# A hybrid layer's attention with its tokens in the order own block, other block: two centring matrices, and the other block masked by two constant rows

## The chip, the cores and the metric

One Trainium2 chip, all 8 of its cores, each running the same program on its own inputs without talking to the others. Four batches of 1024 tokens are spread over eight cores: two cores share a batch, both compute the recurrent part and the first expert stage for all its 1024 tokens, and each then computes attention and the second expert stage for its own 512, in four blocks of 128 tokens. Core s of a pair (s is 0 or 1) owns every second block, beginning with block s. The metric is the device time of one execution in microseconds, that of the slowest core.

## The reference, cut to what matters

```python
x = x + attn_a(layernorm(x))        # RWKV: time mix, channel mix
x = x + ffn(layernorm(x))           # 8 experts, top 2 of them
x = x + attn_b(layernorm(x))        # the part that changes
x = x + ffn(layernorm(x))

# attn_b, 16 heads of 8, N = 1024 tokens, C = 128
xn = (x - mu) * rsqrt(var + 1e-5) * gamma + beta
q, k, v = (heads(xn @ W.T + b) for W, b in ((Wq, bq), (Wk, bk), (Wv, bv)))
attn = einsum('bhnd,bhmd->bhnm', q, k) * scale + rel
attn = where(triu(ones((N, N)), k=1), -inf, attn)   # causal
out = einsum('bhnm,bhmd->bhnd', softmax(attn), v) @ Wo.T + bo
```

## The kernel before, in words

Everything is kept with the 128 channels on the partitions and the tokens along the free dimension. All five engines run hand-ordered lists. In the first half of the program the order is written out with due times (`woven`); in the expert stages a loop over steps, with dictionaries (`between`) that name what is slipped in after which step; in attention one list of events (`numbered`, L1059 to L1084) that every engine walks through in the same order, each taking its own kind. Each wait is on a semaphore named in the code.

**Expert stage f1** has 16 steps (two token halves of 512 by eight experts). A step on TensorE is six z matmuls (L774 to L776), one that spreads the gates (L785), four of L859 and L860 and two of L867; ScalarE does L796 and L816, VectorE L807 (gate) and L834 (the low part `gated_lo`). Between the steps stands the entry into attention for the first 512 tokens, X's first half: the norm `ln4` (centre L254 after step 9's z, variance L265, then ScalarE, VectorE L292 and ScalarE's affine L299), the own tokens (`dve_own`, L1130), the keys (`pe_keys` L1157, `act_keys` L1161, `dve_keys` L1167 to L1172) and the queries (`pe_queries` L1176, `act_queries`, `dve_queries`).

**Norm.** `Norm.pe_centre` (L247) multiplies a chunk by the matrix I - 1/C in one fp32 matmul of 512 columns; VectorE multiplies the centred chunk, still in PSUM, by the inverse root, and ScalarE applies gamma and beta into `H`.

**Own tokens.** A core needs queries only for its own blocks, but the program is the same on both cores. So `blend` (L1122) computes, for every pair of blocks, own[0] x even block + own[1] x odd block with two VectorE instructions (L1125, L1127), where `own` is (1, 0) or (0, 1) by core, into `HO`; queries are made from `HO`. `pool_own_x` (L1140) does the same with X for the residual.

**Attention.** Queries and keys are split in three bf16 parts, so a score is one bf16 matmul whose contraction holds 48 rows of query and key parts, 60 rows of relative bias, and 2 rows that subtract the row maxima (`MAX0`, `ROWS` = 110). SyncE and GpSimd lay these rows out with DMAs into `QL`, `QU` (queries) and `KK` (keys): key rows from a constant (`sp_attention_early`, L1096), bias rows (L1106, L1109), key parts (L1227), query parts (L1238), maxima (L1259). First come the **pieces** (L1286): scores without the maxima rows, 512 keys wide, whose maxima VectorE takes (L1361 with the mask added, L1364 without), through a ring of three PSUM banks that VectorE frees. Then the **score blocks** (L1312) are computed transposed, keys on partitions, 256 or 128 queries wide, and exponentiated by ScalarE (L1438) into what the value matmuls (L1330) read. The list puts pieces of later groups between score blocks of earlier ones; a group is a half of the own tokens by four heads, eight groups in all.

**The mask.** In token order a pair of key blocks holds the core's own block and the other core's block, and which is which depends on the core. For s = 0 the own block is masked as a triangle and the other entirely; for s = 1 the other is not masked and the own is a triangle. So each score block of the diagonal pair gets a second matmul (L1316), the identity by one of the two mask blocks of `mask_t`, which adds 0 or -1e30:

```python
masked = kb >= 4 * half
m = e.matmul(ps[:, c0:c0 + n], KK[0:ROWS, ...], query_columns(...)[0:ROWS], start=True, stop=not masked, ...)
if masked:
    m = e.matmul(ps[:, c0:c0 + P], at_col["ident16"], at_col["mask_t"][:, (kb % 2) * P:(kb % 2 + 1) * P],
                 start=False, stop=True, skip_group_check=True)
```

Of the kernel before, what the change touches and what calls it, by code (L numbers as in the profile page):

```python
# [17 lines left out]
ALU = mybir.AluOpType  # L18
# [3 lines left out]
P = 128  # L22
CORES = 8
B, T, C = 4, 1024, 128
PER_BATCH = CORES // B
NOWN = T // PER_BATCH
SLOTS = NOWN // P
# [14 lines left out]
REL0 = QK_ROWS  # L42
MAX0 = REL0 + 3 * SW
MAX_PARTS = 2
# [23 lines left out]
def packs_of_scores(half):  # L68
# [18 lines left out]
    "f": [("gate", E), ("b1", E * HB), ("order", E), ("b2rep", P), ("b2_at", 2)],  # L87
    "at": [("wqkv", 3 * P), ("wo", P), ("mask", CH), ("own", 2)],
    "rel": [("rel", NH * S), ("grid_own", NOWN)],
    "bits": [("ident16", P), ("mask_t", 2 * P), ("pick_e", E)],  # L90
}
# [5 lines left out]
def build(nc, x, w, out):  # L97
    with ExitStack() as ctx:
# [99 lines left out]
        def chunk(t, q):  # L198
            return t[:, q * CH:(q + 1) * CH]
# [13 lines left out]
        class Norm:  # L213
# [6 lines left out]
            def __init__(self, tag, n, src, dst, src_ready, banks, twice=False, affine=None, keep=None,  # L220
                         bank_free=None, after=None, bufs=None, width=TC, var_banks=None):
# [25 lines left out]
            def pe_centre(self, e, c):  # L247
                self.src_ready(e, c)
                before = [k for k in range(c) if self.banks[k] == self.banks[c]]
                if before:  # L250
                    e.wait_ge(self.normed, self.base + before[-1] + 1)
                elif self.bank_free:
                    self.bank_free(e, c)
                e.matmul(self.cent_ps(c), at_col["centre"], self.src(c), start=True, stop=True,  # L254
                         skip_group_check=True).then_inc(self.centred, 1)
# [739 lines left out]
        def cut_work(n, dt=F32):  # L995
# [22 lines left out]

        a_names = ("own_h", "own_x", "k_mm", "k_hi", "k_split", "q_mm", "q_f32", "q_split", "vs", "prep", "v_mm", "q0_ld", "q_ld", "q1_ld", "q2_ld",
                   "k_ld", "u_ld", "rel_ld", "key_rows", "ready", "free", "n3", "n3c", "mxt", "scores", "exps", "pv",  # L1020
# [10 lines left out]
        last_unit = [max(n for n, (v, _, _) in enumerate(UNITS) if v == u) for u in range(len(GROUPS))]  # L1031
        entry = {0: [("norm", 1), ("own", 1)], 2: [("keys", 1)], 4: [("queries", 1)], 6: [("values", 0)], 9: [("values", 1)],
                 13: [("bias", 0)]}
# [62 lines left out]
        def sp_attention_early(e):  # L1096

            ln3.wait_normed(e, NT)
            e.wait_ge(w_split, NWP)
            keys = KK[REL0:REL0 + KEY_ROWS, :, :, :].rearrange("p a b n -> p (a b) n")  # L1100
            e.dma_start(keys, w["key_rows"].unsqueeze(1).to_broadcast([KEY_ROWS, NH, T])).then_inc(A["key_rows"], 16)
            rows = [slice(REL0 + p * SW, REL0 + (p + 1) * SW) for p in range(3)]
            for g in range(HG):
                e.wait_ge(rel_done, g + 1)
                for p in range(3):
                    e.dma_start(QL[rows[p], g, :, :], REL3[g][0:SW * HG, p, :]).then_inc(A["rel_ld"], 16)  # L1106
            for g in range(HG):
                for p in range(3):
                    e.dma_start(QU[rows[p], g, :, :], REL3[g][(S - SW) * HG:, p, HQ:]).then_inc(A["rel_ld"], 16)  # L1109
# [10 lines left out]
        own = at_col["own"]  # L1120

        def blend(e, dst, src, chunks, signal):  # L1122
            d = dst.rearrange("p (s n) -> p s n", n=P)
            two = src.rearrange("p (s two n) -> p s two n", two=2, n=P)
            e.tensor_scalar(d, two[:, :, 0, :], own[:, 0:1], None, ALU.mult).then_inc(signal, 1)  # L1125
            e.wait_ge(signal, 2 * chunks + 1)
            e.scalar_tensor_tensor(out=d, in0=two[:, :, 1, :], scalar=own[:, 1:2], in1=d, op0=ALU.mult,  # L1127
                                   op1=ALU.add).then_inc(signal, 1)

        def dve_own(e, h):  # L1130
            ln4.wait_done(e, h + 1)
            if h == 0:
                e.wait_ge(s_c["at"], 16)
            else:
                e.wait_ge(A["q_split"], 3)
            blend(e, HO[:, h * HQ:(h + 1) * HQ], H[:, h * CH:(h + 1) * CH], h, A["own_h"])

# [36 lines left out]
        def pe_queries(e, h, ps=q_first, made=A["q_mm"]):  # L1174
            e.wait_ge(A["own_h"], 2 * (h + 1))
            e.matmul(ps[:, 0:HQ], wq[:, 0, :], HO[:, h * HQ:(h + 1) * HQ], start=True, stop=True).then_inc(made, 1)  # L1176

# [39 lines left out]
        def sp_keys(e, h):  # L1217
            if h == 0:
                e.wait_ge(A["key_rows"], 16)
            for p in range(3):  # L1220
                if p == 0:
                    e.wait_ge(A["k_hi"], h + 1)
                else:
                    e.wait_ge(A["k_split"], 3 * h + p + 1)
                for r in [r for r in range(TERMS) if K_PARTS[r] == p]:
                    dst = KK[r:QK_ROWS:TERMS].rearrange("p a b n -> p (a b) n")[:, :, h * CH:(h + 1) * CH]
                    e.dma_start(dst, K3[h][p]).then_inc(A["k_ld"], 16)  # L1227
# [36 lines left out]
        def pe_attention(e):  # L1264
            e.wait_ge(A["key_rows"], 16)
            e.wait_ge(A["rel_ld"], REL_LOADS)
# [7 lines left out]
            for kind, u, arg, no in numbered:  # L1274
# [27 lines left out]
                elif kind == "scores":  # L1302
# [7 lines left out]
                    for j, kb, q0, n, c0 in PACKS[half][k][i][b]:  # L1310
                        masked = kb >= 4 * half
                        m = e.matmul(ps[:, c0:c0 + n], KK[0:ROWS, g, j, kb * P:(kb + 1) * P],  # L1312
                                     query_columns(half, g, j, kb >= 4, q0, n)[0:ROWS], start=True, stop=not masked,
                                     skip_group_check=True)
                        if masked:
                            m = e.matmul(ps[:, c0:c0 + P], at_col["ident16"],  # L1316
                                         at_col["mask_t"][:, (kb % 2) * P:(kb % 2 + 1) * P], start=False, stop=True,
                                         skip_group_check=True)
                    m.then_inc(A["scores"], 1)
# [29 lines left out]
        def dve_attention(e):  # L1349
            for kind, u, arg, no in numbered:  # L1350
# [17 lines left out]
                elif kind == "norm":  # L1368
                    ln4.dve(e, arg)
                elif kind == "own":  # L1370
                    dve_own(e, arg)
                elif kind == "keys":
# [52 lines left out]
        def act_attention(e):  # L1425
            for kind, u, arg, no in numbered:
# [12 lines left out]
                elif kind == "copy_out":  # L1439
# [4 lines left out]
                    if u >= 2:  # L1444
# [14 lines left out]
                     lambda e, q: (ln2, ln3)[q].wait_normed(e, NT))  # L1459
        ln4 = Norm("ln4", HALVES, lambda c: chunk(X, c), lambda c: chunk(H, c), lambda e, c: e.wait_ge(f1.added, c + 1),  # L1460
                   (1, 6), twice=True, affine=(GAM, BET), after=ln1, bufs=WIDE_BUFS, width=CH, var_banks=(5, 7))
        ln5 = Norm("ln5", NOWN // TC, lambda c: tile(XO, c), lambda c: tile(X, c),
# [119 lines left out]
        def _(e):  # L1582
            tm.dve_prepare(e)
            for stage, c in woven(
# [9 lines left out]
                stage(e, c)  # L1594
            f1.dve(e, {12: [(ln4.dve, 0)], 14: [(dve_own, 0)], 15: [(dve_keys, 0)]}, F1_LOOP)
            f1.dve_add(e, 1)
# [29 lines left out]
def shape_constants(s):  # L1626
# [7 lines left out]

    two = np.where(np.arange(2 * P)[None, :] > (np.arange(P) + s * P)[:, None], NEG, 0.0).astype(np.float32)
    mask = np.zeros((P, CH), np.float32)
    mask[:, CH - 2 * P:] = two
# [5 lines left out]
    keys[3 * SW:3 * SW + MAX_PARTS] = 1.0  # L1643
    return {
# [4 lines left out]
        "ident16": bf16_bits(eye), "pick_e": bf16_bits(pick_e),  # L1649
        "mask_t": bf16_bits(np.concatenate([two[:, :P].T, two[:, P:].T], axis=1)),  # L1650
        "key_rows": bf16_bits(keys),
    }
# [33 lines left out]
def core_inputs(inputs):  # L1686
# [3 lines left out]
    for core in range(CORES):  # L1690
# [3 lines left out]
             for g, fields in PACKED.items()}  # L1694
        m["W1"], m["W2"], m["key_rows"] = v["W1"], v["W2"], v["key_rows"]
        m["x"] = np.ascontiguousarray(x[b].T)
# [21 lines left out]
```

## Time and profile before

| | us |
|---|---|
| median of 3 plain runs | 281.6 (281.13 to 281.69) |
| the profiled execution, its own time | 283.35 |
| span of its slowest core (core 3) | 281.5 |
| spans of the other cores | 277.1 to 280.0 |
| busy in that span: TensorE, VectorE, ScalarE, GpSimd | 238.4, 197.3, 163.3, 72.3 |

The time of the profiled execution is 1.85 us more than the span of its slowest core. Of the chain of work that ended last, TensorE holds 54%, VectorE 23%, ScalarE 6%, DMA 5%. The mean granted TensorE clock is 0.909 of full speed on core 3 and 0.925 to 0.947 on the others. Roughly: recurrent part to 80 us, first expert stage to 140, attention to 241, second expert stage to the end. The code lines in the profile are those of the kernel as printed above. A timeline row gives start, duration, engine, line, operation and tiles; a bracket gives the idle time ahead of it and what ended that. Adjacent matmuls overlap, so their spacing is read from starts, not from durations.

### The profile page before, as it was taken

What the parts mean: (1) busy time and instruction counts of PE and PEld (TensorE: products, weight loads), DVE (VectorE), ACT (ScalarE), POOL (GpSimd) and SP (SyncE); (2) the same over time, 40 slices, a digit from 0 to 9 for tenths busy, and PEclk for the clock granted to TensorE, in tenths of its full rate; (3) what the DMA queues carried; (4) which work ended last, traced back from release to release, by engine and by line L of the source; (5) the groups of instructions that cost most, each with busy time, mean ns of one, the idle gap of its engine ahead of it and who ended that gap; (6) DMA issues with size and microseconds to landing.
All of it is one profiled execution on the core that took longest, in us unless ns stands there. A gap on an engine that the chain in (4) does not pass through costs nothing.

```text
span 281.5 us, 4153 instructions; the slowest of 8 cores (277.1 to 281.5 us)
## 1 busy us (share of the span) xinstructions
PE 238.4 (85%) x1425; PEld 154.7 (55%) x1425; DVE 197.3 (70%) x458; ACT 163.3 (58%) x266; POOL 72.3 (26%) x76
## 2 busy tenths in 40 slices
PE   2899395659799999899737899998989899789994
PEld 1474174347667776676402556654555465465772
DVE  0479998882679979887926888898878400266874
ACT  3567876674679658587431215455464776236871
POOL 1015685941422239940010900000000000010042
PEclk9999567997999999999955659999999999769999
DMA  5960000000000079211241620000000000000000
GB/s 126 299 218 0 2 0 2 0 0 0 0 2 0 14 100 210 73 53 51 72 109 41 131 57 3 1 4 1 3 2 1 5 1 2 0 2 0 0 0 37
DMA packets 8724, 11.42 MB, mean 41 GB/s; under 512 B 912, under 2 KB 6768, under 8 KB 8448
## 3 DMA queue, kind: packets, MB, share of 16 engines
q1 hardware_dynamic: 7960, 10.50, 14.6%
q0 software_dynamic: 336, 0.46, 1.0%
q10 hardware_dynamic: 408, 0.20, 0.3%
q8 instruction: 11, 0.18, 0.3%
q14 instruction: 9, 0.07, 0.1%
HBM read 6.62 MB, written 0.26 MB: 24 GB/s over the span
## 4 chain that ended last, share of the span: by engine, by line
PE 54%; DVE 23%; issue 9%; ACT 6%; DMA 5%; POOL 2%; SPq 1%; DVEq 0%; ACTq 0%
PE pair L1330 7%; PE pair L1312 6%; PE pair L1286 5%; PE pair L774 4%; PE pair L776 3%; PE pair L775 3%; PE pair L867 3%; DVE gated_lo L834 3%; PE pair L1316 3%; PE pair L859 2%; PE pair L860 2%; DVE work L1361 2%; DMA c_tm<-in_tm 2%; DMA QL<-c_tm 2%; PE pair L254 2%
## 5 line engine op out<-in xcount | busy, mean ns | idle before, releaser
L1438 ACT ACTIVATE under_gated<-pair 128x1024 f32<-128x1024 f32 x40 | 40.3, 1024 | 35.4 <-PE pair L1316 27.2
L1361 DVE CUSTOM_DVE_ANT_0 work<-pair,c_at 128x512 bf16<-128x512 f32 (+1 forms) x64 | 32.5, 554 | 6.9 <-PE pair L1286 6.1
L807 DVE TENSOR_TENSOR work<-work,pair 128x1024 f32<-128x1024 f32 (+1 forms) x25 | 29.4, 1178 | 9.8 <-PE pair L785 6.4
L796 ACT ACTIVATE work<-pair,c_f 128x512 f32<-128x512 f32 x48 | 30.1, 682 | 7.8 <-PE pair L776 7.6
L816 ACT ACTIVATE gated_hi<-work 128x1024 fp32r<-128x1024 f32 (+1 forms) x25 | 25.5, 1026 | 9.2 <-DVE work L807 6.5
L834 DVE TENSOR_TENSOR gated_lo<-work,gated_hi 128x1024 fp32r<-128x1024 f32 (+1 forms) x23 | 30.2, 1321 | 0.5 <-ACT gated_hi L816 0.4
L1286 PE MATMUL pair<-KK,QL 108*128 108x512 bf16 (+1 forms) x64 | 23.3, 418 | 4.5 <-DMA QL<-c_tm 3.8
L1312 PE MATMUL pair<-QL,KK 110*128 110x256 bf16 (+1 forms) x128 | 24.1, 271 | 0.4 <-DMA QU<-work 0.4
L657 POOL TENSOR_TENSOR h_lo<-X,h_hi 128x256 fp32r<-128x256 f32 x2 | 1.4, 724 | 85.0 <-ACT h_hi L653 85.0
L859 PE MATMUL pair<-gated_hi,w_hi 128*128 128x512 f32 x48 | 23.1, 482 | 0.0
L1330 PE MATMUL pair<-under_gated,VS 128*32 128x256 f32 (+1 forms) x384 | 22.3, 350 | 0.1
L1316 PE MATMUL pair<-c_bits 128*128 128x128 bf16 x128 | 22.3, 227 | 0.0
L774 PE MATMUL pair<-h_hi,w_hi 128*128 128x512 f32 x48 | 21.4, 445 | 0.8 <-issue 0.8
L1364 DVE TENSOR_REDUCE work<-pair 128x1 f32<-128x512 f32 x32 | 20.5, 684 | 1.3 <-PE pair L1286 0.9
L776 PE MATMUL pair<-h_hi,w_lo 128*128 128x512 f32 x48 | 19.8, 412 | 0.0
L775 PE MATMUL pair<-h_lo,w_hi 128*128 128x512 f32 x48 | 19.7, 410 | 0.0
L860 PE MATMUL pair<-gated_hi,w_lo 128*128 128x512 f32 x48 | 18.9, 393 | 0.0
L254 PE MATMUL pair<-X,c_first 128*128 128x256 f32 (+1 forms) x20 | 9.1, 543 | 9.2 <-DMA c_first<-in_first 4.6
L867 PE MATMUL pair<-gated_lo,w_hi 128*128 128x512 f32 x48 | 15.5, 404 | 0.2
L1316 PEld LDWEIGHTS pair<-c_bits 128*128 128x128 bf16 x128 | 13.1, 102 | 3.9 <-issue 0.8
L1312 PEld LDWEIGHTS pair<-QL,KK 110*128 110x128 bf16 x128 | 12.2, 102 | 5.4 <-ACT under_gated L1438 1.1
L389 PE MATMUL pair<-H,KK 128*128 128x256 f32 x48 | 14.5, 465 | 0.6 <-DVE work L448 0.6
(209 smaller groups left out, 490.9 us busy)
## 6 DMA issues: line engine op xcount, KB each, us to landing
QL<-in_W SPq DMA_DIRECT2D x2, 1024.0 KB, 11.7
KK<-in_key_rows SPq DMA_DIRECT2D x1, 2048.0 KB, 17.0
KK<-under_h SPq DMA_DIRECT2D x12, 128.0 KB
QL<-REL SPq DMA_DIRECT2D x12, 80.0 KB
c_cm<-in_cm SPq DMA_DIRECT2D x1, 640.0 KB, 7.4
c_at<-in_at SPq DMA_DIRECT2D x1, 513.0 KB, 13.0
X<-in_x SPq DMA_DIRECT2D x4, 128.0 KB, 5.6
QU<-REL SPq DMA_DIRECT2D x12, 40.0 KB
```

Source lines behind the costliest of these rows:

```text
L774: e.matmul(ps[:, k, :], w1_hi[:, ex, ks], h_hi[:, at], start=True, stop=False)
L776: m = e.matmul(ps[:, k, :], w1_lo[:, ex, ks], h_hi[:, at], start=False, stop=True)
L796: ins = e.activation(R[s % 2][:, k, :], self.z_ps[s % 2][:, k, :], ACT.Relu, bias=at_col["b1"][:, ex * HB + k:ex * HB + k + 1])
L807: e.tensor_tensor(HGT[s % 2][:, ks, :], R[s % 2][:, ks, :], self.g_ps.unsqueeze(1).to_broadcast([P, ks.stop - ks.start, CH]), ALU.mult).th ...
L834: e.tensor_tensor(HG_LO[:, s % NHG, ks, :], HGT[s % 2][:, ks, :], HG_HI[:, s % NHG, ks, :].bitcast(F32), ALU.subtract).then_inc(made, 1)
L859: e.matmul(yb, w2_hi[:, ex, k, :], HG_HI[:, s % NHG, k, :], start=False, stop=False)
L1286: m = e.matmul(bk[:, c0:c0 + n], query_columns(half, g, j, k0 >= CH, slot * P, P)[0:MAX0], KK[0:MAX0, g, j, k0:k0 + n], start=True, stop=T ...
L1312: m = e.matmul(ps[:, c0:c0 + n], KK[0:ROWS, g, j, kb * P:(kb + 1) * P], query_columns(half, g, j, kb >= 4, q0, n)[0:ROWS], start=True, sto ...
L1316: m = e.matmul(ps[:, c0:c0 + P], at_col["ident16"], at_col["mask_t"][:, (kb % 2) * P:(kb % 2 + 1) * P], start=False, stop=True, skip_group ...
L1330: m = e.matmul(PVB[32 * j:32 * j + 32, q0:q0 + n], VS[:, g, v0:v0 + 32], PR[unit_no[u, arg, i] % NPR][:, b, c0:c0 + n], start=(kb == 0), s ...
L1361: ins = e.tensor_tensor_reduce(dump[no % 2][i][:, 0:n], bk[:, c0:c0 + n], at_col["mask"][:, CH - n:], 1.0, 1e8 * NEG, ALU.add, ALU.max, dst)
L1438: e.activation(PR[n % NPR], s_ps[n % 2][:, :, :], ACT.Exp).then_inc(A["exps"], 1)
```

## The change

`H` no longer holds a half's four blocks in token order, but as own block, other block, own block, other block. The reordering is done while centring: `centre_even` is the centring matrix on cores with s = 0 and zero on the others, `centre_odd` the reverse, and own side and other side are each the sum of both matrices applied to even and odd blocks. The blends of H go, with their waits; the queries read every second block of `H` directly. The own block's mask is now the same triangle on every core. The other block's mask is constant per core and stands in two new rows of the contraction (`MASK0`, so `MAX0` = 110 and `ROWS` = 112): a key row that is -1e30 in the other block (only for s = 0) by a query row that is 1 in the matching slot. The query rows are written by two new DMAs in `sp_attention_early`; SyncE and TensorE wait for all three loads of that semaphore. The constants group `at`, now also awaited ahead of `ln4`'s centring, grows by the two matrices; `bits` loses one mask block. X stays in token order.

```diff
-MAX0 = REL0 + 3 * SW
+MASK0 = REL0 + 3 * SW
+MAX0 = MASK0 + 2
...
+                if self.own_first:
+                    ps, blocks = (t.rearrange("p (a two n) -> p a two n", two=2, n=P) for t in (self.cent_ps(c), self.src(c)))
+                    for side in range(2):
+                        for k, part in enumerate(("centre_even", "centre_odd")):
+                            m = e.matmul(ps[:, :, side, :], at_col[part], blocks[:, :, (side + k) % 2, :], start=(k == 0),
+                                         stop=(k == 1), skip_group_check=True)
+                    m.then_inc(self.centred, 1)
+                    return
                 e.matmul(self.cent_ps(c), at_col["centre"], self.src(c), start=True, stop=True,
...
-        entry = {0: [("norm", 1), ("own", 1)], 2: [("keys", 1)], 4: [("queries", 1)], 6: [("values", 0)], 9: [("values", 1)],
+        entry = {0: [("norm", 1)], 2: [("keys", 1)], 4: [("queries", 1)], 6: [("values", 0)], 9: [("values", 1)],
...
+            def mask_rows(dst, q0, n):
+                e.dma_start(dst[MASK0:MAX0].rearrange("p a b n -> p (a b) n"),
+                            w["query_rows"][:, q0:q0 + n].unsqueeze(1).to_broadcast([2, NH, n])).then_inc(A["key_rows"], 16)
+            mask_rows(QL, 0, NOWN)
             rows = [slice(REL0 + p * SW, REL0 + (p + 1) * SW) for p in range(3)]
...
+            mask_rows(QU, NOWN, HQ)
...
-        def dve_own(e, h):
-            ln4.wait_done(e, h + 1)
...
         def pe_queries(e, h, ps=q_first, made=A["q_mm"]):
-            e.wait_ge(A["own_h"], 2 * (h + 1))
-            e.matmul(ps[:, 0:HQ], wq[:, 0, :], HO[:, h * HQ:(h + 1) * HQ], start=True, stop=True).then_inc(made, 1)
+            ln4.wait_done(e, h + 1)
+            own_h = H[:, h * CH:(h + 1) * CH].rearrange("p (s two n) -> p s two n", two=2, n=P)[:, :, 0, :]
+            e.matmul(ps[:, 0:HQ], wq[:, 0, :], own_h, start=True, stop=True).then_inc(made, 1)
...
         def pe_attention(e):
-            e.wait_ge(A["key_rows"], 16)
+            e.wait_ge(A["key_rows"], 16 * 3)
...
-                        masked = kb >= 4 * half
+                        masked = kb >= 4 * half and kb % 2 == 0
...
-            f1.dve(e, {12: [(ln4.dve, 0)], 14: [(dve_own, 0)], 15: [(dve_keys, 0)]}, F1_LOOP)
+            f1.dve(e, {12: [(ln4.dve, 0)], 15: [(dve_keys, 0)]}, F1_LOOP)
...
+        def ln4_ready(e, c):
+            e.wait_ge(s_c["at"], 16)
+            e.wait_ge(f1.added, c + 1)
```

## Rows read from the trace of the kernel before

**Rows 1.** Chain that ended last, shares by line, core 3: 163-181.4, 181.4-190.4, 190.4-225, 225-241 us

```profile
by line: PE pair L1286 37.4%; PE pair L1312 26.5%; PE pair L1330 17.0%; PE pair L1316 15.3%; PE pair L1292 3.9%; PE pair L1337 2.0%; issue 0.0%
...
by line: PE pair L1286 19.6%; DMA QU<-work 18.9%; PE pair L1330 12.3%; PE pair L1312 10.1%; DVE work L1364 9.3%; PE pair L1316 7.8%; SPq L1259 6.8%; issue 5.4%; PE pair L1337 4.1%; DVE under_h L1391 2.5%; DVE work L1388 2.4%; DVE work L1383
...
by line: PE pair L1330 26.5%; PE pair L1312 18.8%; PE pair L1286 14.4%; issue 7.5%; DVE work L1361 7.2%; DVE work L1364 6.9%; PE pair L1316 5.4%; DMA QU<-work 4.9%; PE pair L1337 4.0%; PE pair L1292 2.4%; DVE work L1417 1.5%; PE pair L1346 
...
by line: PE pair L1330 32.9%; PE pair L1312 31.6%; PE pair L1316 11.8%; PE pair L1337 7.2%; ACT under_gated L1438 6.5%; DVE H L1394 2.7%; issue 2.7%; PE pair L1342 2.6%; ACT X L1446 2.5%; DVE under_h L1391 1.5%; DVE work L1388 1.4%
```

**Rows 2.** Stretch, us, busy PE, PEld, DVE, ACT, POOL, clock, DMA share, GB/s

```profile
148.00:163.00 15.00, 12.53 (x42) 6.21 (x42) 11.88 (x43) 3.10 (x11) 6.73 (x10) 0.61 0.37 81
163.00:169.30 6.30, 6.30 (x33) 3.78 (x33) 5.16 (x24) 1.77 (x2) 0.00 (x0) 0.50 0.22 62
163.00:181.40 18.40, 18.40 (x178) 11.06 (x178) 15.57 (x56) 7.96 (x9) 0.00 (x0) 0.83 0.08 23
181.40:190.40 9.00, 8.71 (x103) 5.46 (x99) 8.18 (x28) 4.82 (x7) 0.00 (x0) 1.00 0.01 4
190.40:225.00 34.60, 31.70 (x345) 17.82 (x346) 25.97 (x85) 19.39 (x22) 0.00 (x0) 1.00 0.01 2
225.00:241.00 16.00, 14.51 (x200) 9.00 (x197) 1.39 (x7) 10.35 (x12) 0.00 (x0) 1.00 0.01 1
```

**Rows 3.** The same for L1316 alone: PE, PEld, clock, DMA share, GB/s

```profile
163.00:181.40 18.40, 8.13 (x40) 4.47 (x40) 0.83 0.08 23
181.40:190.40 9.00, 3.84 (x24) 2.35 (x24) 1.00 0.01 4
190.40:225.00 34.60, 5.39 (x32) 3.13 (x32) 1.00 0.01 2
225.00:241.00 16.00, 4.89 (x32) 3.13 (x32) 1.00 0.01 1
```

**Rows 4.** Timeline of TensorE at the end of a half: start us, us, what

```profile
188.42 0.22 PE L1316 MATMUL pair<-c_bits 128*128 128x128 bf16 x1
188.48 0.22 PE L1312 MATMUL pair<-QL,KK 110*128 110x128 bf16 x1
```

**Rows 5.** Chain in order of time, end of the first expert stage: start us, us, what

```profile
120.35 0.86 PE pair L254 x2
...
131.10 0.49 DVE work L807
```

**Rows 6.** Timeline 131 to 143 us, VectorE, ScalarE, SyncE's issues, TensorE

```profile
131.30 3.15 SPq L1109 DMA_DIRECT2D QU<-REL  x4
...
134.90 1.06 ACT L816 ACTIVATE gated_hi<-work 128x1024 fp32r<-128x1024 f32 x1 [0.57 <-DVE work L807]
...
135.86 0.35 DVE L1125 TENSOR_SCALAR XP<-H,c_at 128x256 f32<-128x256 f32 x1
136.65 1.22 DVE L834 TENSOR_TENSOR gated_lo<-work,gated_hi 128x1024 fp32r<-128x1024 f32 x1
...
136.61 4.46 SPq L1227 DMA_DIRECT2D KK<-under_h  x6
...
140.37 1.12 PE L254 MATMUL pair<-X,c_first 128*128 128x512 f32 x2 [1.50 <-DVE X L874]
...
141.11 1.93 SPq L1238 DMA_DIRECT2D QL<-c_tm  x2
```

**Rows 7.** Busy us by stretch, columns as in rows 2: the loads ahead of attention

```profile
138.00:146.00 8.00, 4.07 (x8) 1.18 (x6) 3.62 (x8) 2.33 (x5) 0.79 (x1) 0.75 0.53 142
```

**Rows 8.** Timeline where attention opens: start us, us, what, idle time before it and its releaser

```profile
147.25 0.35 DVE L1125 TENSOR_SCALAR XP<-H,c_at 128x256 f32<-128x256 f32 x1 [0.88 <-ACT H L299]
...
148.00 1.01 PE L1286 MATMUL pair<-KK,QL 108*128 108x512 bf16 x2 [3.75 <-DMA QL<-c_tm]
...
152.87 1.22 PE L1176 MATMUL pair<-XP,c_at 128*128 128x256 f32 x2 [1.29 <-DVEq L1374]
```

**Rows 9.** Busy us by stretch, columns as in rows 2, core 0

```profile
163.00:169.30 6.30, 5.74 (x47) 3.73 (x47) 5.50 (x24) 3.07 (x3) 0.00 (x0) 0.83 0.12 33
```

More of the change, by code:

```diff
@@ L87 @@
     "f": [("gate", E), ("b1", E * HB), ("order", E), ("b2rep", P), ("b2_at", 2)],
-    "at": [("wqkv", 3 * P), ("wo", P), ("mask", CH), ("own", 2)],
+    "at": [("wqkv", 3 * P), ("wo", P), ("mask", CH), ("own", 2), ("centre_even", P), ("centre_odd", P)],
     "rel": [("rel", NH * S), ("grid_own", NOWN)],
-    "bits": [("ident16", P), ("mask_t", 2 * P), ("pick_e", E)],
+    "bits": [("ident16", P), ("mask_t", P), ("pick_e", E)],
 }
@@ L220, in __init__ @@
             def __init__(self, tag, n, src, dst, src_ready, banks, twice=False, affine=None, keep=None,
-                         bank_free=None, after=None, bufs=None, width=TC, var_banks=None):
+                         bank_free=None, after=None, bufs=None, width=TC, var_banks=None, own_first=False):
+                self.own_first = own_first
                 self.width, self.var_banks = width, var_banks
@@ L1017, in build @@
         ATTT = H[:, 0:NOWN]
-        a_names = ("own_h", "own_x", "k_mm", "k_hi", "k_split", "q_mm", "q_f32", "q_split", "vs", "prep", "v_mm", "q0_ld", "q_ld", "q1_ld", "q2_ld",
+        a_names = ("own_x", "k_mm", "k_hi", "k_split", "q_mm", "q_f32", "q_split", "vs", "prep", "v_mm", "q0_ld", "q_ld", "q1_ld", "q2_ld",
                    "k_ld", "u_ld", "rel_ld", "key_rows", "ready", "free", "n3", "n3c", "mxt", "scores", "exps", "pv",
@@ L1120, in build @@
         own = at_col["own"]
[L1122 to L1128, printed above, removed]
-        def dve_own(e, h):
-            ln4.wait_done(e, h + 1)
[L1132 to L1136, printed above, removed]
         other_x = cut_work(NOWN).rearrange("p (s n) -> p s n", n=P)
@@ L1264, in pe_attention @@
         def pe_attention(e):
-            e.wait_ge(A["key_rows"], 16)
+            e.wait_ge(A["key_rows"], 16 * 3)
             e.wait_ge(A["rel_ld"], REL_LOADS)
@@ L1316, in pe_attention @@
                             m = e.matmul(ps[:, c0:c0 + P], at_col["ident16"],
-                                         at_col["mask_t"][:, (kb % 2) * P:(kb % 2 + 1) * P], start=False, stop=True,
-                                         skip_group_check=True)
+                                         at_col["mask_t"], start=False, stop=True, skip_group_check=True)
                     m.then_inc(A["scores"], 1)
@@ L1369, in dve_attention @@
                     ln4.dve(e, arg)
-                elif kind == "own":
-                    dve_own(e, arg)
                 elif kind == "keys":
@@ L1459, in build @@
                      lambda e, q: (ln2, ln3)[q].wait_normed(e, NT))
-        ln4 = Norm("ln4", HALVES, lambda c: chunk(X, c), lambda c: chunk(H, c), lambda e, c: e.wait_ge(f1.added, c + 1),
-                   (1, 6), twice=True, affine=(GAM, BET), after=ln1, bufs=WIDE_BUFS, width=CH, var_banks=(5, 7))
+        def ln4_ready(e, c):
+            e.wait_ge(s_c["at"], 16)
+            e.wait_ge(f1.added, c + 1)
+        ln4 = Norm("ln4", HALVES, lambda c: chunk(X, c), lambda c: chunk(H, c), ln4_ready,
+                   (1, 6), twice=True, affine=(GAM, BET), after=ln1, bufs=WIDE_BUFS, width=CH, var_banks=(5, 7), own_first=True)
         ln5 = Norm("ln5", NOWN // TC, lambda c: tile(XO, c), lambda c: tile(X, c),
@@ L1633, in shape_constants @@
     b2_at[32:48] = (-1, 0)
-    two = np.where(np.arange(2 * P)[None, :] > (np.arange(P) + s * P)[:, None], NEG, 0.0).astype(np.float32)
+    after = np.where(np.arange(P)[None, :] > np.arange(P)[:, None], NEG, 0.0).astype(np.float32)
     mask = np.zeros((P, CH), np.float32)
-    mask[:, CH - 2 * P:] = two
+    mask[:, CH - 2 * P:CH - P] = after
     m = grid_rows()
@@ L1642, in shape_constants @@
         keys[p * SW:(p + 1) * SW, T // 2:] = m[T // 2:, S - SW:].T
-    keys[3 * SW:3 * SW + MAX_PARTS] = 1.0
+    keys[MAX0 - REL0:MAX0 - REL0 + MAX_PARTS] = 1.0
+    if s:
+        keys = keys.reshape(KEY_ROWS, SLOTS, 2, P)[:, :, ::-1].reshape(KEY_ROWS, T)
+    queries = np.zeros((2, NOWN + HQ), np.float32)
+    for i in range(2):
+        if s == 0:
+            keys[MASK0 - REL0 + i].reshape(SLOTS, 2, P)[i::2, 1] = NEG
+        for q0 in (0, NOWN):
+            queries[i, q0 + i * P:q0 + (i + 1) * P] = 1.0
     return {
@@ L1649, in shape_constants @@
         "ident16": bf16_bits(eye), "pick_e": bf16_bits(pick_e),
-        "mask_t": bf16_bits(np.concatenate([two[:, :P].T, two[:, P:].T], axis=1)),
-        "key_rows": bf16_bits(keys),
+        "centre_even": (eye - np.float32(1.0 / C)) * np.float32(1 - s),
+        "centre_odd": (eye - np.float32(1.0 / C)) * np.float32(s),
+        "mask_t": bf16_bits(after.T), "key_rows": bf16_bits(keys), "query_rows": bf16_bits(queries),
     }
@@ L1694, in core_inputs @@
              for g, fields in PACKED.items()}
-        m["W1"], m["W2"], m["key_rows"] = v["W1"], v["W2"], v["key_rows"]
+        for name in ("W1", "W2", "key_rows", "query_rows"):
+            m[name] = v[name]
         m["x"] = np.ascontiguousarray(x[b].T)
```

## The prediction

> **What bounds the kernel now.** I read, in this order, the chain of work that ended last in four stretches of the attention, the busy times of the engines in the same stretches, the mask matmuls alone, and then single instructions around the way into attention. The profiled execution took 283.35 us, its slowest core (core 3) has a span of 281.5 us, and the median of the plain runs is 281.6 us, so I add my differences to 281.6 and leave the 1.85 us around the span alone.
>
> The attention of core 3 runs from 148 to 241 us. From 163 to 181.4 us the chain lies on TensorE: 37.4 + 26.5 + 17.0 + 15.3% for four of its lines, and the mask matmul of L1316 is one of them [rows 1]. From 225 to 241 us the same holds, with 11.8% for L1316 [rows 1]. In between, TensorE shares the chain with VectorE and with a load of row maxima (DMA QU<-work, 18.9% of the stretch 181.4 to 190.4) [rows 1]. VectorE is the runner-up: it is busy 15.57 of 18.4 us, then 8.18 of 9.0, 25.97 of 34.6 and in the last stretch only 1.39 of 16.0 us [rows 2]. The reader should see a TensorE-bound attention whose second engine has 2.8 us of air in the first stretch, 0.8 in the second and 8.6 in the third. The 15 us from 148 to 163 hold no mask matmul; VectorE is busy 11.88 of them, at a mean clock of 0.61 [rows 2].
>
> **What the masks give back.** The masks stand on 40, 24, 32 and 32 of the 128 blocks by stretch [rows 3]. The profile gives one some 0.2 us, but these are pipelined: one starts at 188.42 and the next matmul at 188.48, while 128 columns at the higher clock level come to 0.053 us [rows 4]. L1316 holds 11.8% of the last 16 us, 1.9 us for 32 masks, 0.059 each [rows 1]. I take 0.057 us. The change drops every second one, the one of an odd key block: 20, 12, 16 and 16. At 0.057 us that is 1.14 + 0.68 + 0.91 + 0.91 = 3.65 us of TensorE's time. How much reaches the end depends on who waits:
> - 163 to 181.4: VectorE has 2.8 us of air, so I credit 1.1.
> - 181.4 to 190.4: VectorE is nearly full (8.18 of 9.0), and it makes the maxima whose load is waited for [rows 1, 2]. TensorE getting faster mostly makes it wait longer. I credit 0.2.
> - 190.4 to 225: the chain changes between the two; L1316 holds 5.4% of 34.6 us [rows 1]. I credit half, 0.5.
> - 225 to 241: VectorE is done; all of it, 0.9.
>
> Sum 2.7 us, with 0.9 (only the last stretch) and 3.65 as its two ends. The Trainium skill (TensorE: Matmul & The Clock Gate, Back-to-back issue gap) puts a sustained stream of weight load and 128-column matmul at about 81 ns each, not at the 56 ns of the isolated gap; an estimate by that page would give back 64 x 0.081 = 5.2 us instead of 3.65. The rows of this kernel speak for the smaller figure.
>
> The rows of the contraction go from 108 and 110 to 110 and 112; the columns that stream are the same, so I cost this at nothing. VectorE's masked maxima keep their shape and cost the same.
>
> **What centring costs.** The fourth norm centres 512 columns with one fp32 matmul, two passes; in the first expert stage these hold the chain for 0.86 us, at 120.35 [rows 5]. After the change each half takes four matmuls of 256 columns: 1024 columns, so 1.72 us. From there the chain never leaves TensorE until it goes over to VectorE's L807 at 131.10 [rows 5]. So the extra 0.86 us of the first half delays all that follows: the keys' matmul, their split and the keys' loads. No row shows an fp32 matmul that reads and writes two blocks of 128 with a gap between them. If the gap cost nothing, +0.86; if it halved the rate, 1.72 more; below +0.86 it can hardly come, since the columns must stream. I take +0.86, as blocks of 128 columns are streamed at full rate everywhere else [rows 4].
>
> The second half's centring starts at 140.37 [rows 6]. Its result is needed by the keys' matmul that stands behind the first maxima of attention; the norm is through at 147.25, when VectorE's blend begins, and TensorE begins attention at 148.00 after waiting 3.75 us for a load of QL [rows 8]. One more 0.86 us here, together with the shift of its start, lies inside a delay that the load suffers too. Cost nothing; cover gone (the clock falls during it), up to 1.7 us.
>
> **What dropping the blends gives.** VectorE's two instructions per half go. In the first half they begin at 135.86 and hold back gated_lo, which starts at 136.65 [rows 6]. Its input, ScalarE's rounding of L816, is there at 134.90 + 1.06 = 135.96 [rows 6], so VectorE's line up to the split of the queries gains 0.7 us. But the way into attention does not end on that line alone: SyncE issues the keys' six loads from 136.61 to 141.07 and the queries' two from 141.11 to 143.04 without a gap [rows 6], and the queues move 142 GB/s through all of 138 to 146 us [rows 7]. That train begins with the high part of the keys, which does not wait for the blend and comes 0.86 us later. So the 0.7 us gained buys nothing, and attention opens 0.86 us later. If the last-issued query load decided instead, it would be 0.86 - 0.7 = +0.2. In the second half the blend at 147.25 falls into the same wait for QL [rows 8], and the queries' matmul at 152.87 waits for VectorE to release its bank (L1374), not for the blend [rows 8]: nothing.
>
> **Loads.** Two more issues on SyncE, some 0.75 us each by its neighbours [rows 6]. The one into QL goes behind the key rows, long before the bias rows; the one into QU goes before the twelve of L1109, which end at 134.45, two microseconds before SyncE has work again at 136.61 [rows 6]. Covered; without cover 0.75. TensorE's wait at the top of attention now wants three loads instead of one; both new ones stand in the queue ahead of loads it waits for anyway. The constants grow by 128 columns of 4 bytes twice and shrink by one of 2 bytes; they arrive in the first 25 us and are used at 120 us: nothing.
>
> **Sum.** -2.7 + 0.86 = -1.84 us, so 281.6 - 1.84 = 279.8 us. The time that one cannot tell from no change is 0.2%, 0.56 us.
>
> **Rivals.**
> - All masks were on the path, because VectorE's waits are themselves waits for TensorE's maxima products, or the opening is decided by the queries: -3.65 + 0.86 or + 0.2, 278.2 to 278.8. For it: TensorE leads the chain in every stretch [rows 1]. Against: VectorE at 8.18 of 9.0 us. Chance 0.15, and 0.02 for the page's spacing above, by which the credit of 2.7 would be 3.8, and 278.6.
> - VectorE takes over as soon as TensorE gets faster: the masks give 1.1 (last stretch and a little), centring costs 0.86, so 281.4. For it: 8.18 of 9.0 and 10 us of pieces in order. Against: 2.8 us of air in the first stretch. Or split blocks stream at half rate, which ends at the same value. Chance 0.17.
> - Slower: the clock. Core 3 spends all of 163 to 169.3 at 0.50 of full clock with 33 matmuls, core 0 the same stretch at 0.83 with 47 [rows 2, 9]. VectorE is busy 5.16 of these 6.3 us [rows 2] and partly sets the pace, so with the masks gone TensorE streams fewer columns in the same time, and its clock may return later. Each further microsecond at half clock in TensorE-bound work costs half of one: if it stays down for six more, 3.0 us are lost against 2.7 gained, and with centring at 0.86, +1.2, 282.8. It decides from about 4 us more. The Trainium skill (TensorE: Matmul & The Clock Gate, HAM oscillation) says that bursts of matmuls with waits between them put the clock back to half; the trace agrees with 0.61 in the stretch of 148 to 163 us. Against: after 169.3 the clock is 1.00 throughout [rows 2]. Chance 0.13.
> - The change does not do what it says, because the new loads or the wait for three loads hold up the keys: 0.75, and -1.1 remains, 280.5. Chance 0.03.
>
> **The numbers.** The forecast has 0.50, its own range 279.0 to 280.6. Faster by more than 0.2%: 0.46 + 0.17 + 0.04 + 0.02 = 0.69; within 0.2%: 0.03 + 0.10 + 0.01 = 0.14; slower: 0.01 + 0.03 + 0.13 = 0.17. Below 278.0 I leave 0.08, above 282.2 0.12: range 278.0 to 282.2.
>
> **What would show it.** L1316's successor has 64 instructions, not 128, and the stretch after VectorE's last maxima is 0.9 us shorter. The centring line has eight instructions of 256 columns per half and holds 1.7 us. The first product of attention starts 0.9 us later than 148.0, again after a wait for QL. VectorE's share of the chain between 181 and 225 us grows. The forecast is wrong if attention opens earlier than before, if centring holds over 2.5 us, or if a second core falls to core 3's clock between 160 and 175 us.

## The result and the profile after

The changed kernel takes 279.57 us in the median, the one before 281.60: a ratio of 0.9933, 95% interval 0.9914 to 0.9951, that is 1.9 us less (1.4 to 2.4). The profiled execution has a span of 277.6 us on its slowest core, now core 6, and 274.0 to 276.9 on the others. Measured a second time, the same kernel gave 0.9930 (0.9910 to 0.9949).

The same stretches as in [rows 2] and [rows 3], of the changed kernel, core 6: busy times by engine (TensorE, its weight loads, VectorE, ScalarE, GpSimd), clock, DMA share and GB/s; then the mask matmuls alone, now line 1318.

```profile
148.00:163.00 15.00, 11.70 (x42) 5.71 (x42) 11.49 (x42) 3.10 (x11) 6.72 (x10) 0.68 0.37 81
163.00:181.40 18.40, 17.34 (x167) 9.75 (x167) 16.22 (x57) 8.73 (x10) 0.00 (x0) 0.91 0.08 23
181.40:190.40 9.00, 8.19 (x88) 4.56 (x90) 8.52 (x29) 4.37 (x5) 0.00 (x0) 1.00 0.02 4
190.40:225.00 34.60, 31.80 (x344) 17.40 (x348) 25.43 (x86) 19.82 (x22) 0.00 (x0) 1.00 0.01 3
```

```profile
163.00:181.40 18.40, 4.87 (x22) 2.27 (x22) 0.91 0.08 23
181.40:190.40 9.00, 2.05 (x10) 0.98 (x10) 1.00 0.02 4
190.40:225.00 34.60, 4.20 (x20) 1.95 (x20) 1.00 0.01 3
225.00:241.00 16.00, 2.35 (x12) 1.16 (x12) 0.95 0.01 2
```

There are 64 masks instead of 128. Up to 190 us TensorE has more gaps than before (busy 17.34 of 18.4 us where it was busy throughout, then 8.19 of 9.0 where it was 8.71) and VectorE fewer (16.22 where it had 15.57, 8.52 where it had 8.18) [rows 2]. The windows are the same, but what runs in them has shifted a little, and it is another core. Who leads is seen in the shares of the chain of work that ended last from 163 to 225 us, first of the kernel before, then of the changed one:

```profile
by line: PE pair L1286 22.0%; PE pair L1330 21.5%; PE pair L1312 19.8%; PE pair L1316 8.7%; DVE work L1364 5.2%; issue 5.0%; DVE work L1361 4.0%; PE pair L1337 3.4%; DMA QU<-work 2.7%; PE pair L1292 2.5%; SPq L1259 1.0%; DVE work L1417 0.8%
```

```profile
by line: PE pair L1331 22.0%; PE pair L1314 14.4%; PE pair L1288 13.6%; issue 12.9%; DVE work L1362 12.1%; DVE work L1365 7.7%; PE pair L1338 3.6%; DMA QU<-work 2.8%; PE pair L1318 2.5%; PE pair L1294 1.3%; DVE work L1416 1.1%; SPq L1261 1.
```

The mask line falls from 8.7 to 2.5%, and VectorE's two maxima lines (1361 and 1364, now 1362 and 1365) rise from 9.2 to 19.8%. The time in which the profile names no wait ("issue") rises too, from 5.0 to 12.9%.

What the change costs is in the chain in order of time (start us, us, what) that leads into attention:

```profile
119.53 0.23 PE pair L796
119.76 1.73 PE pair L261 x8
121.48 0.23 PE pair L870
...
131.08 0.25 PE pair L796
131.32 0.04 DVEq L840
131.36 0.04 issue
131.40 0.49 DVE work L818
...
140.68 0.44 DVE c_tm L1194
141.11 0.92 SPq L1240
142.03 0.04 issue
142.07 5.73 DMA QL<-c_tm
147.80 0.46 issue
148.26 1.01 PE pair L1288 x2
```

The centring holds the chain for 1.73 us where it held it for 0.86 [rows 5], and the chain still goes over to VectorE only behind TensorE's last spread. Its end runs through VectorE's split of the queries (1194) and SyncE's load of them; e6 below tests whether that line really sets the opening.

Cores start the expert stage some tenths of a microsecond apart, and which core is profiled as the slowest changes. So I read all comparisons below from marks: the starts of single lines on each core (the view of one line gives its first and last start), counted from the first transpose of the gates (line 752, 763 after) of the same core, and averaged over the eight cores of the profiled execution. With that zero, the keys' matmul has a standard deviation of at most 0.08 us over the cores. The view gives starts to 0.1 us, so a mean over eight cores is good to some 0.03 us.

| kernel | keys' matmul | queries split | attention opens | first score to last piece | last piece to last score | last score to the end |
|---|---|---|---|---|---|---|
| before | 53.42 | 60.38 | 67.34 | 57.21 | 15.70 | 43.44 |
| changed | 54.30 | 60.60 | 68.19 | 55.86 | 14.77 | 42.51 |
| changed, again | 54.35 | 60.62 | 68.25 | 55.80 | 14.78 | 42.66 |
| e1, masks back | 54.34 | 60.64 | 68.26 | 56.99 | 15.67 | 42.75 |
| e2, one centring matmul | 53.45 | 59.74 | 67.32 | 55.84 | 14.76 | 43.10 |
| e3, blends back | 54.32 | 61.24 | 68.42 | 55.84 | 14.77 | 42.70 |
| e4, light VectorE | 54.34 | 60.64 | 68.23 | 50.30 | 14.49 | 42.67 |
| e5, the same, masks back | 54.31 | 60.61 | 68.31 | 52.94 | 15.41 | 42.83 |
| e6, keys early | 52.92 | 60.60 | 66.68 | 55.85 | 14.75 | 43.08 |
| e7, norm and keys early | 51.86 | 61.58 | 67.59 | 55.85 | 14.76 | 42.80 |
| e8, before, 192 masks | 53.47 | 60.42 | 67.47 | 58.50 | 16.51 | 42.95 |
| e9, before, keys early | 52.10 | 60.41 | 66.30 | 57.03 | 15.69 | 43.09 |

"Queries split" is the start of the last of VectorE's three split instructions, "attention opens" the first piece (line 1286), a score is line 1312. The changed kernel opens 0.85 us later, and then is 1.35 us shorter up to the last piece and 0.93 shorter from there to the last score block. The last column moves by 0.6 us between kernels that are the same there. The granted clock of 236 to 256 us, averaged over the cores, goes with it in part: 0.850 before, 0.891 and 0.881 in the two runs of the changed kernel, 0.850 in e2 and 0.854 in e6.

### The profile page after: what moved, and what is told of

Its sections match the earlier page's. It is cut to its first block, busy times and chain, and to the rows that moved or that the text cites. A ratio compares the mean times of both kernels' runs of the same rounds, so it can differ in the third digit from the quotient of the medians.

```text
span 277.6 us, 4047 instructions; the slowest of 8 cores (274.0 to 277.6 us)
## 1 busy us (share of the span) xinstructions
PE 231.8 (84%) x1373; PEld 150.6 (54%) x1373; DVE 195.0 (70%) x454; ACT 163.1 (59%) x266; POOL 72.3 (26%) x76
## 4 chain that ended last, share of the span: by engine, by line
PE 49%; DVE 25%; issue 10%; ACT 6%; DMA 5%; POOL 2%; SPq 1%; DVEq 0%; ACTq 0%
PE pair L1331 7%; PE pair L1314 5%; DVE work L1362 4%; PE pair L1288 4%; PE pair L785 4%; PE pair L786 3%; PE pair L787 3%; PE pair L878 3%; PE pair L870 3%; PE pair L871 3%; DVE gated_lo L845 2%; PE pair L559 2%; DMA c_tm<-in_tm 2%; DMA QL<-c_tm 2%; PE pair L796 2%
## 5 line engine op out<-in xcount | busy, mean ns | idle before, releaser
L1288 PE MATMUL pair<-KK,QL 110*128 110x512 bf16 (+1 forms) x64 | 22.3, 397 | 6.7 <-DMA QL<-c_tm 4.4
L1314 PE MATMUL pair<-QL,KK 112*128 112x256 bf16 (+1 forms) x128 | 23.1, 267 | 0.4 <-DMA QU<-work 0.4
L1288 PEld LDWEIGHTS pair<-KK,QL 110*128 110x128 bf16 x64 | 5.9, 104 | 16.2 <-DVE work L1362 8.4
L1314 PEld LDWEIGHTS pair<-QL,KK 112*128 112x128 bf16 x128 | 11.7, 100 | 5.5 <-ACT under_gated L1437 1.1
L400 PE MATMUL pair<-H,KK 128*128 128x256 f32 x48 | 13.5, 439 | 0.6 <-DVE work L459 0.6
L1331 PEld LDWEIGHTS pair<-under_gated,VS 128*32 128x32 f32 x384 | 9.7, 109 | 7.6 <-issue 3.6
L1318 PE MATMUL pair<-c_bits 128*128 128x128 bf16 x64 | 13.5, 224 | 0.0
```

Source lines behind the costliest of these rows:

```text
L1288: m = e.matmul(bk[:, c0:c0 + n], query_columns(half, g, j, k0 >= CH, slot * P, P)[0:MAX0], KK[0:MAX0, g, j, k0:k0 + n], start=True, stop=T ...
L1331: m = e.matmul(PVB[32 * j:32 * j + 32, q0:q0 + n], VS[:, g, v0:v0 + 32], PR[unit_no[u, arg, i] % NPR][:, b, c0:c0 + n], start=(kb == 0), s ...
```

## The experiments

**e0, the changed kernel again**, as the yardstick of e1 to e3.

> The changed kernel itself, as the yardstick for the three that run with it. Theory: 0.993 of the kernel before, about 279.6 us; attention opens (first product of a piece) some 0.5 us later than before in the mean of the cores, the stretch from the first to the last piece is 1.2 us shorter and the one from the last piece to the last score block 0.9 us shorter.

Measured: 0.9930 (0.9910 to 0.9949), 279.81 us. The marks repeat within 0.06 us up to the last score. I had expected the opening 0.5 us later than in the kernel before; it is 0.9 later.

**e1, the masks alone undone.**

```diff
-masked = kb >= 4 * half and kb % 2 == 0
+masked = kb >= 4 * half
...
-    m = e.matmul(ps[:, c0:c0 + P], at_col["ident16"], at_col["mask_t"], ...)
+    m = e.matmul(ps[:, c0:c0 + P], at_col["ident16"], at_col["mask_t"][:, (kb % 2) * P:(kb % 2 + 1) * P], ...)
...
-"mask_t": bf16_bits(after.T)
+"mask_t": bf16_bits(np.concatenate([after.T, 0 * after], axis=1))
```

> The changed kernel with the second mask matmul back on every block of the diagonal, adding a block of zeros where the mask row already masks: 128 mask matmuls instead of 64. Theory (the masks gave about 2.1 us of the 3.65 us that they take on TensorE, since VectorE paces part of the attention): 2.1 us more than the changed kernel, 0.9 of them after the last piece. Rival (all masks on the path): 3.65 us more. Rival (VectorE paces everything but the tail): 0.9 to 1.1 us more. The opening of attention unchanged in each.

Measured: 1.0002 (0.9982 to 1.0021), so 2.0 us above the changed kernel. By the marks it is 1.19 us up to the last piece and 0.89 behind it, 2.1 us. 64 masks at 0.057 us are 3.65 us of TensorE; 48 of them, 2.74 us, lie ahead of the last piece, and 1.2 of that reaches the end.

**e2, the centring alone undone.** The fourth norm is centred by one matmul, so the blocks stay in token order; the reordering of H is left out.

```diff
-                   (1, 6), twice=True, ..., var_banks=(5, 7), own_first=True)
+                   (1, 6), twice=True, ..., var_banks=(5, 7))
```

> The changed kernel with the fourth norm centred by one matmul of 512 columns again, so the blocks stay in token order (the reordering is left out). Theory: keys' matmul and opening of attention 0.86 us earlier than in the changed kernel, all of it kept to the end: 0.86 us less. Rival (the extra columns are hidden by ScalarE's and VectorE's steps in the expert stage): no change. Rival (blocks with a gap stream at half rate): over 1.7 us less, which the trace of the changed kernel with 1.73 us for eight passes already speaks against.

The chain in order of time of e2, around the entry:

```profile
118.58 0.86 PE pair L265 x2
...
129.33 0.49 DVE work L818
...
139.96 5.85 DMA QL<-c_tm
...
146.26 1.01 PE pair L1288 x2
```

Keys' matmul 0.90 us earlier, opening 0.93 earlier, last score 0.99 earlier. The whole kernel gains less, 0.9915 against 0.9930 (0.4 us, intervals overlap); the last column of the table gives 0.44 us back, with the clock of 0.850 against 0.881 there. The price of centring at the opening is shown; what of it the end of the kernel sees in one execution depends on the clock behind attention.

**e3, the blends alone put back**, two VectorE instructions per half as before the change, with TensorE's query matmuls waiting for them; their result is not read.

```diff
-entry = {0: [("norm", 1)], ...
+entry = {0: [("norm", 1), ("own", 1)], ...
...
-            ln4.wait_done(e, h + 1)
+            e.wait_ge(A["own_h"], 2 * (h + 1))
             own_h = H[...]
...
-f1.dve(e, {12: [(ln4.dve, 0)], 15: [(dve_keys, 0)]}, F1_LOOP)
+f1.dve(e, {12: [(ln4.dve, 0)], 14: [(dve_own, 0)], 15: [(dve_keys, 0)]}, F1_LOOP)
```

> The changed kernel with the two blends of VectorE back at their old places and TensorE's query matmuls waiting for them (their result is not used). Theory (the opening of attention is set by the train of loads that begins with the keys' high part, not by the split of the queries): no change, within 0.2 us; split of the queries 0.7 us later, first piece not later. Rival (the query line sets the opening): 0.7 us more.

Timeline of e3, core 6 (start us, us, engine, line, what, idle time before it):

```profile
136.09 0.34 DVE L1145 TENSOR_SCALAR XP<-H,c_at 128x256 f32<-128x256 f32 x1
...
136.87 1.22 DVE L845 TENSOR_TENSOR gated_lo<-work,gated_hi 128x1024 fp32r<-128x1024 f32 x1
...
136.84 1.99 SPq L1240 DMA_DIRECT2D KK<-under_h  x3
139.24 1.92 SPq L1240 DMA_DIRECT2D KK<-under_h  x3
...
141.22 1.51 SPq L1251 DMA_DIRECT2D QL<-c_tm  x2
...
148.38 0.38 PE L1299 MATMUL pair<-KK,QL 110*128 110x512 bf16 x1 [3.92 <-DMA QL<-c_tm]
```

The blend again holds back gated_lo, the queries are split 0.62 us later, and the opening moves by 0.17. The kernel takes 0.9925, the same as the changed one. SyncE issues from 136.84 to 142.7 us, but not without a gap: the first three loads are the keys' high part, which needs no split, the next three wait 0.4 us (138.83 to 139.24) for VectorE's split of the keys, which the blend delays. The kernel before has the same gap, the changed one has not:

```profile
136.61 1.98 SPq L1227 DMA_DIRECT2D KK<-under_h  x3
139.01 2.06 SPq L1227 DMA_DIRECT2D KK<-under_h  x3
```

```profile
136.92 1.99 SPq L1229 DMA_DIRECT2D KK<-under_h  x3
138.95 1.93 SPq L1229 DMA_DIRECT2D KK<-under_h  x3
140.92 2.06 SPq L1240 DMA_DIRECT2D QL<-c_tm  x2
```

All that this gap and the later split cost at the opening is the 0.17 us.

**e4 and e5, who swallows the rest of the masks.** VectorE takes the maxima over the first half of each piece's columns only, and the exponential scales its input by 0.01; half of the maxima's reading is left out. e4 has 64 masks, e5 128.

```diff
-    ins = e.tensor_reduce(dst, bk[:, c0:c0 + n], AX.X, ALU.max)
+    ins = e.tensor_reduce(dst, bk[:, c0:c0 + n // 2], AX.X, ALU.max)
...
-    e.activation(PR[n % NPR], s_ps[n % 2][:, :, :], ACT.Exp)
+    e.activation(PR[n % NPR], s_ps[n % 2][:, :, :], ACT.Exp, scale=0.01)
```

> The changed kernel with VectorE made lighter: the row maxima are taken over the first half of each piece's columns only (and the exponential scales its input by 0.01 to stay finite), so half of VectorE's reading in attention is left out; TensorE's work is untouched. Theory (VectorE paces part of 163 to 225 us): first score block to last piece falls from 55.8 us to 50 to 53 us. Rival (TensorE alone paces it): within 0.5 us of 55.8.

> The same light VectorE with the second mask matmul back on every diagonal block (128 instead of 64). Theory (it was VectorE that swallowed 1.4 us of the masks' 3.65 us): against the light kernel the stretch from the first score block to the last piece is 2.5 to 2.9 us longer, where with the full VectorE it was 1.2, and the tail again 0.9. Rival (something else swallows it, such as the loads of the maxima or ScalarE): 1.2 to 1.5 us again.

Busy times of e4 from 163 to 212 us, columns as above, and its chain from 162 to 212 us:

```profile
163.00:212.00 49.00, 48.26 (x511) 28.16 (x515) 30.62 (x147) 27.50 (x31) 0.00 (x0) 0.97 0.03 9
```

```profile
by line: PE pair L1288 27.0%; PE pair L1314 24.9%; PE pair L1331 24.4%; PE pair L1318 5.9%; DMA QL<-work 5.6%; PE pair L1338 3.7%; PE pair L1294 2.9%; issue 2.2%; DVE work L1362 1.9%; DVE work L1365 1.3%; PE pair L1347 1.0%; PE pair L1343 0
```

First score to last piece is 50.30 us with 64 masks and 52.94 with 128: 2.64 us for 48 masks, 0.055 each, which is their full spacing. With the full VectorE the same 48 masks were worth 1.19. So VectorE swallowed the difference, as the theory had it. TensorE is busy 48.26 of 49 us in e4, and VectorE's maxima hold 3.2% of the chain instead of 19.8. The clock does not enter into it: at 163 to 170 us it is 0.92 on average over the cores in both. The kernels take 274.65 and 277.39 us, 2.7 us apart where the marks, with the 0.92 behind the last piece, add up to 3.6; the intervals of the two (0.9692 to 0.9802 and 0.9778 to 0.9849) are too wide to hold against that.

**e6 and e7, what sets the opening.** e6 moves the first half's keys one expert step forward, e7 the norm as well.

```diff
 e6:
-f1.pe(e, {..., 11: [(ln4.pe_var, 0)], 14: [(pe_keys, 0)], 15: [(pe_queries, 0)]}, F1_LOOP)
+f1.pe(e, {..., 11: [(ln4.pe_var, 0)], 13: [(pe_keys, 0)], 15: [(pe_queries, 0)]}, F1_LOOP)
...
-f1.act(e, {..., 13: [(ln4.act_affine, 0)], 15: [(act_keys, 0)]}, F1_LOOP)
+f1.act(e, {..., 13: [(ln4.act_affine, 0)], 14: [(act_keys, 0)]}, F1_LOOP)
 e7: variance 10, keys 12 on TensorE; square 9, scale 11, affine 12, keys 13 on ScalarE; ln4.dve 11 on VectorE
```

> The changed kernel with the first half's keys matmul one expert step earlier on TensorE and ScalarE's rounding of it one step earlier, nothing else moved. Theory (the opening of attention is set by the train of loads that begins with the keys' high part): the train starts up to 2 us earlier, bounded by SyncE's last bias load at about 135.3, so the opening comes 1 to 1.5 us earlier relative to the expert stage and the kernel takes 278.5 us, or 0.989 of the one before. Rival (the last query part, which VectorE makes last, sets it): no change, or slightly slower since ScalarE's rounding now holds up the last expert's.

> The changed kernel with the whole chain of the first half's norm pulled forward: variance one step earlier, scaling, VectorE's product and affine one step earlier, keys' matmul and rounding two steps earlier. Theory: as the run before, no better by more than 0.3 us, since SyncE is not free before about 135.3. Rival: faster by another 1 us, if SyncE's issues are not the bound.

SyncE's issues in e6 (core 2), and TensorE's first piece:

```profile
125.66 8.73 SPq L1126 DMA_DIRECT2D QU<-REL  x11
135.34 1.99 SPq L1229 DMA_DIRECT2D KK<-under_h  x3
138.74 1.97 SPq L1229 DMA_DIRECT2D KK<-under_h  x3
140.76 1.34 SPq L1240 DMA_DIRECT2D QL<-c_tm  x2
```

```profile
146.94 1.01 PE L1288 MATMUL pair<-KK,QL 110*128 110x512 bf16 x2 [2.98 <-DMA QL<-c_tm]
```

The queries are split at 60.60, exactly as in the changed kernel, and yet attention opens 1.57 us earlier. The train of key loads was the bound, although the chain of the changed kernel runs through the split. What went early is the high part alone: this core and the changed kernel's core 6 have their zero at the same time (80.06 and 80.05 us), so the rows can be laid side by side. The first three loads are issued 1.58 us earlier, the other three, which wait for VectorE, only 0.21, and the queries' two are through 0.9 us earlier. Whether the opening gains from their earlier issue or from less traffic beside them was not separated. The kernel takes 278.27 us, 0.9887 (0.9866 to 0.9907), and is the fastest of those that compute the whole layer. In e7 the keys' matmul runs another 1.06 us earlier, but the expert steps behind them, and with them the split of the queries, come 0.98 us later, and so does, by 0.91, the opening against e6: 279.68 us, 0.9917 (0.9885 to 0.9949). The expectation of "no better" held, for a reason that I had not given. SyncE starts the keys' loads at 135.39, right behind its last bias load (134.53 to 135.29), which is the limit that I had named and still 0.8 us earlier than in e6 by the marks; what puts the opening later is VectorE's line. From e6 on the opening follows the split by 6.0 to 6.1 us.

**e8, more masks on the kernel before**, each odd block's mask matmul issued twice.

```diff
+    for again in range(1 + kb % 2):
         m = e.matmul(ps[:, c0:c0 + P], at_col["ident16"], ..., stop=again == kb % 2, ...)
```

> The kernel before with the mask matmul of every odd diagonal block issued twice: 192 mask matmuls instead of 128. Theory (TensorE and VectorE pace the stretch by turns): the added ones cost more than the removed ones gave, since TensorE now leads: first score block to last piece 1.5 to 2.7 us longer, tail 0.9 longer, in all 2.4 to 3.6 us. Rival (a removed or added mask is worth 2.1/64 us either way): 2.1 us.

The chain's shares from 163 to 225 us:

```profile
by line: PE pair L1331 22.4%; PE pair L1286 21.5%; PE pair L1312 20.3%; PE pair L1317 14.2%; issue 4.1%; DVE work L1362 4.0%; DVE work L1365 3.8%; PE pair L1338 3.0%; PE pair L1292 2.8%; DVE work L1418 0.8%; PE pair L1347 0.8%; PE pair L134
```

By the marks 1.29 us more up to the last piece and 0.81 behind it: 2.1 us, what removal gave, with the opposite sign. My theory that an added mask costs more than a removed one gives fell in the marks; the kernel's time, 1.0094 (1.0054 to 1.0134), is too wide to tell 2.1 from 3. Yet the chain gives VectorE's maxima only 7.8% here. So the share of a line in the chain does not price it: L1316 held 8.7% of 62 us, 5.4 us, and dropping half of it returned 1.2 to 1.35, not 2.7.

**e9, the early keys without the change.** The same two edits as e6, on the kernel before.

> The kernel before with nothing of the change, only the first half's keys matmul and ScalarE's rounding one expert step earlier. Theory (the train of loads sets the opening in both kernels): opening 1 to 1.6 us earlier, 280.2 us. In this kernel the blend stands on VectorE's line, whose query split ends at about 141.4; if that line then sets the opening, as rival, the gain is only 0.3 to 0.9 us, and dropping the blends has a worth of its own that appears only once the keys go early.

The chain in order of time (core 6):

```profile
134.51 0.27 DVE XP L1125
134.78 0.02 issue
134.81 0.48 DVE XP L1127
135.29 1.14 DVE gated_lo L834
...
139.57 0.44 DVE c_tm L1192
140.00 0.30 issue
140.30 4.65 DMA QL<-c_tm
144.95 0.41 issue
145.37 1.01 PE pair L1286 x2
```

Opening 1.04 us earlier, 280.40 us, 0.9953 (0.9930 to 0.9975). The split of the queries stays at 60.41, and the opening follows it by 5.89 us: in this kernel the line with the blends leads as soon as the keys are early. The opening gains 0.5 us less than e6 gained; that the blends are what makes this difference is read from the chain, as no run took them out of this kernel. The opening's 1.04 us lies at the lower end of the first theory, the kernel's 1.2 us between the two.

## Why the prediction was right

Its number, 279.8 us, was met by 279.57, and its mechanism is shown: a gain from the masks of which VectorE keeps a part, less one centring. That the number came so close is in part luck, as the sum below tells. The steps did not all measure what I wrote.

- **Masks behind VectorE's end (0.9 us).** 0.93 in the marks, 0.89 in e1, for 16 masks. Right.
- **Masks ahead of it (1.1 + 0.2 + 0.5 = 1.8 us).** 1.35 in the marks, 1.19 in e1. The mis-sized term is the 1.1 for 163 to 181.4 us. The starts of single scores split the sum, counted from the first score and averaged over the cores: the 41st score (at 181.8 us on core 3 before) comes after 17.91 us before and 17.20 after, the 65th (190.5 us) after 26.61 and 25.88. So the first stretch gave 0.7 us and not 1.1 (0.55 in e1), the second 0.02 and not 0.2, the third 0.6 where I had 0.5. I took VectorE's idle 2.8 us for air that TensorE could fill. A mask ahead of the last piece was worth 0.43 of its spacing in e1, 0.47 in e8 and 0.49 in the change, in either direction. That the ring of three banks and the fixed order of the list keep VectorE's gaps open when TensorE is faster is my reading; no run varied the ring. All masks together gave 2.1 us in e1 and 2.3 in the change, not 2.7. The engine that takes the rest is the one named, as e4 and e5 show.
- **Spacing of 0.057 us.** e4 and e5 give 0.055, and 0.81 to 0.93 us for 16 in the tail. An estimate by the Trainium skill's 81 ns for a sustained stream (TensorE: Matmul & The Clock Gate, Back-to-back issue gap) would be 48 x 0.081 = 3.9 us between e4 and e5, against 2.64 measured, and the measurement decides.
- **Centring (+0.86 us, on the path).** 1.73 us for eight passes, keys 0.88 and opening 0.85 later, and 0.93 back in e2. Right, and blocks with a gap stream at full rate.
- **Second centring, hidden.** In the timeline below it holds TensorE for 1.97 us and TensorE still waits 4.35 us for the load of QL behind it; nothing of it is seen in the opening. Right.
- **Blends (nothing).** 0.17 us at the opening in e3, no difference in the time. Right as long as the key train leads; in e9, where it does not, the line with the blends sets the opening. One reading under it was wrong: SyncE did not issue the keys' loads without a gap, it waited 0.4 us for VectorE behind the third (138.59 to 139.01 us, rows under e3).
- **Loads (nothing).** The opening moved by the centring's 0.85 us alone. Right.
- **Sum.** 2.7 - 0.86 = 1.84 forecast. Measured by marks up to the last score: 1.35 + 0.93 - 0.85 and 0.16 more between the opening and the first score, 1.3 us. The median fell by 2.0; the marks add up to 2.2. The rest came behind attention: 0.6 us where the clock was 0.891 instead of 0.850 over 236 to 256 us, and 0.3 us behind the last expert matmul. So the close hit owes something to the tail: the mask term was too large by 0.4 to 0.6 us, the 0.16 was not in the sum, and the tail made up for both. No run shows that the clock made the 0.6. The 2.1 us lie between the rival in which VectorE takes over altogether (1.1) and my case (2.7), nearer to mine; with all masks on the path it would have been 3.65.
- **Clock rival.** 0.766 on average over the cores at 163 to 170 us before, 0.746 and 0.830 in the two runs after: no loss of that kind. The sign that I had named, a second core at core 3's clock between 160 and 175 us, did appear: cores 0 and 3 are at 0.77 in the changed kernel. But cores 2 and 3 are at 0.77 in the kernel before too, and none in the second run of the changed one, so the sign told nothing.

The timeline of the changed kernel's TensorE, core 6, for the second centring and the opening:

```profile
140.13 1.97 PE L261 MATMUL pair<-X,c_at 128*128 128x256 f32 x8 [1.29 <-DVE X L885]
...
148.26 1.01 PE L1288 MATMUL pair<-KK,QL 110*128 110x512 bf16 x2 [4.35 <-DMA QL<-c_tm]
```

## What to carry to other kernels

When two engines share a stage through a ring of buffers, do not credit one engine's saving up to the other's idle time; price it by adding the same work once, which here gave 43 to 49% of the spacing either way. Before a wait is bought out, ask which transfer opens the next stage: here two blends on VectorE's line were worth 0.17 us, while issuing the keys one step earlier was worth 1.57 us at the opening. Reordering by a multiplication with a zero matrix is not free on an engine that leads the chain: it cost 0.9 of the 2.1 us that it made possible.

## What the runs showed of the hardware

I had not expected that the end would move. Between the last expert matmul's start and the end of the span lie 4.05 us in the kernel before and 4.03 to 4.08 in the two built on it, but 3.71 to 3.76 in the changed one and in all seven built on that, e3 with its blends among them. The last instructions are the same, and the store takes about 2.1 us in both; what causes the 0.3 us was not tried. It lies behind the store: SyncE's last branch (a COMPARE_BRANCH) starts 0.7 to 0.8 us before the end of the span in the kernel before and 0.4 before it in the changed one. Matmuls of 128 columns with a new weight load each kept their spacing of 0.055 us in a stage where TensorE was busy 48.26 of 49 us.
